# A mixture-of-experts decoder block: later keys, earlier input products, a norm for each batch entry, and two banks for the last sums

**Trace summary.** One profiled execution on the slowest core, in us unless ns is written; L12 is line 12 of the kernel. 1 busy time (PEld: TensorE's weight loads), 2 busy tenths in 40 slices (PEclk: granted clock), 3 DMA queues, 4 the chain that ended last, 5 costly groups with the idle time before them and its releaser, 6 DMA issues. The chain is left out here.

```text
span 293.5 us, 6669 instructions; the slowest of 8 cores (289.7 to 293.5 us)
## 1 busy us (share of the span) xinstructions
PE 268.0 (91%) x2717; PEld 222.6 (76%) x2717; DVE 189.0 (64%) x372; ACT 186.0 (63%) x320; POOL 166.0 (57%) x177
## 2 busy tenths in 40 slices
PE   1798786999999899999999999999988889999993
PEld 1577674878888788888888766776876567888882
DVE  3736699897568948473743736885868743764343
ACT  2692876869657678586858656786326746973550
POOL 3093694769998987969696808476806000560000
PEclk9979998999999999999999999999979766999998
DMA  6999968686767176656485740624000000000001
GB/s 140 310 314 305 342 167 246 190 257 181 258 203 249 53 284 232 194 178 216 159 269 174 256 146 3 215 74 147 0 2 2 1 2 0 3 2 0 2 0 37
DMA packets 24971, 42.66 MB, mean 145 GB/s; under 512 B 1842, under 2 KB 17260, under 8 KB 24940
## 3 DMA queue, kind: packets, MB, share of 16 engines
q1 hardware_dynamic: 24780, 42.10, 45.2%
q10 hardware_dynamic: 160, 0.14, 0.1%
HBM read 41.97 MB, written 0.26 MB: 144 GB/s over the span
## 5 line engine op out<-in xcount | busy, mean ns | idle before, releaser
L222 POOL TENSOR_TENSOR g_ws_split<-g_ws_raw,g_ws_split 128x512 bf16<-128x512 f32 x104 | 128.9, 1274 | 77.5 <-ACT g_ws_split L215 59.1
L922 PE MATMUL banks<-g_sh_zt,g_ws_split 128*128 128x256 bf16 x960 | 115.4, 276 | 6.5 <-DVE g_e_hg L982 4.9
L922 PEld LDWEIGHTS banks<-g_sh_zt,g_ws_split 128*128 128x128 bf16 x960 | 94.2, 99 | 20.5 <-DVE g_e_hg L982 6.6
L215 ACT ACTIVATE g_ws_split<-g_ws_raw 128x1024 bf16<-128x1024 f32 x72 | 71.9, 1055 | 2.1 <-DMA g_ws_raw<-in_L_xattn_Wkv 2.1
L941 PE MATMUL banks<-g_ws_split,g_e_hg 128*128 128x256 bf16 x576 | 70.9, 274 | 0.0
L941 PEld LDWEIGHTS banks<-g_ws_split,g_e_hg 128*128 128x128 bf16 x576 | 56.8, 99 | 7.2
L982 DVE TENSOR_TENSOR g_e_hg<-banks,g_e_hg 128x512 bf16<-128x512 f32 x48 | 33.0, 688 | 31.9 <-ACT g_e_hg L966 31.8
L976 DVE SCALAR_TENSOR_TENSOR banks<-banks,g_eb_col,g_e_acted 128x256 f32<-128x256 f32 x64 | 28.1, 485 | 26.3 <-PE banks L922 26.3
L966 ACT ACTIVATE g_e_hg<-banks 128x512 bf16<-128x512 f32 x48 | 28.6, 596 | 21.8 <-DVE banks L976 21.3
L960 ACT ACTIVATE g_e_acted<-banks,g_eb_col 128x256 f32<-128x256 f32 x64 | 26.8, 471 | 18.9 <-PE banks L922 18.9
L222 DVE TENSOR_TENSOR g_ws_split<-g_ws_raw,g_ws_split 128x2048 bf16<-128x2048 f32 x10 | 23.8, 2377 | 0.1
(11 more groups left out here) (273 smaller groups left out, 296.5 us busy)
## 6 DMA issues: line engine op xcount, KB each, us to landing
g_ws_raw<-in_L_ffn_W SPq DMA_DIRECT2D x22, 1024.0 KB, 5.5
g_ws_raw<-in_L_ffn_w SPq DMA_DIRECT2D x16, 512.0 KB, 4.2
g_ws_raw<-in_L_xattn_Wkv SPq DMA_DIRECT2D x4, 1024.0 KB, 8.3
g_ws_split<-in_L_ffn_W SPq DMA_DIRECT2D x2, 1024.0 KB, 17.8
g_ws_raw<-in_L_xattn_Wq SPq DMA_DIRECT2D x1, 1024.0 KB, 5.5
g_ws_raw<-in_L_xattn_Wout SPq DMA_DIRECT2D x1, 1024.0 KB, 5.4
dp_ctx<-in_ctx SPq DMA_DIRECT2D x1, 512.0 KB, 6.2
g_sh_x<-in_x SPq DMA_DIRECT2D x1, 256.0 KB, 3.0
```

The costliest lines, as they stand in the source:

```text
L215: act.activation(self.split[:, i % self.SPLIT, 0, cols], self.source(i)[:, cols], ACT.Copy).then_inc(self.s_high, 1)
L222: last = eng.tensor_tensor(self.split[:, i % self.SPLIT, 1, cols], self.source(i)[:, cols], self.split[:, i % self.SPLIT, 0, cols], ALU.su ...
L922: mm = pe.matmul(self.S.ps[:, bank, i * T:(i + 1) * T], self.in_weights(which, wp)[:, k, m * P:m * P + P], self.S.zt[:, ap, k, :], start=( ...
```

**Old kernel.**

| what | value |
|---|---|
| time, median of 3 runs | 294.84 us (294.55 to 296.29) |
| profiled execution | 295.25 us, span 293.5 us on its slowest core (all cores 289.7 to 293.5) |
| TensorE busy | 268.0 us, 91% of the span |
| VectorE, ScalarE, GpSimd busy | 64%, 63%, 57% |
| high part of a chunk, ScalarE | two of 1055 ns |
| low part of a chunk, GpSimd | four of 1274 ns |
| low part of a chunk, VectorE | one of 2377 ns |
| a ScalarE table load | 1283 ns |
| DMA, 7.3 us slices 2 to 5 of the span | 310, 314, 305 and 342 GB/s |

**Reference program.**

```
x = x + tanh(g_xattn[0]) * depool(layernorm(x), ctx, lens)       # L0: rmsnorm(x) @ W_in.T + b_in + picked decayed sums of rmsnorm(ctx)[:, :256]
x = x + tanh(g_ffn[0])   * moe0(layernorm(x))                    # 8 experts, hidden 1024: (silu(x W1 + b1) * (x W0 + b0)) W2 + b2, top 2 of 8
x = x + tanh(g_xattn[1]) * cross_attention(layernorm(x), ctx)    # 16 heads of 64; keys, values = ctx @ Wkv (512 x 2048); Wq, Wout; layernorm
x = x + tanh(g_ffn[1])   * block1(layernorm(x))                  # latent self-attention, then 8 experts, hidden 512: gelu(x w1 + b1) w2 + b2, top 2 of 8
```

**Modification.** The second key chunk is loaded behind the three chunks of the first expert, and its products, with the low pass of the first key chunk, are made between the units 2 and 3 of the experts. ScalarE copies the depool's operands ahead of the context and of chunk 0, and TensorE makes the depool's products ahead of all key products. The first experts' norm is made for each batch entry by itself, with its root on ScalarE (one more table each for Tanh and for Sqrt). Each of the first two expert chunks is split by GpSimd and VectorE, one half each. Eight fill matmuls (128 x 512) stand between the steps of the index work, where four stood behind it. Gate work on VectorE is spread over more units. In the last experts' sums each batch entry has a bank of its own in the last expert, so that one is added while the other is still made. Left out below are the renamed banks, the gate's split of one function into two, and declarations.

```diff
--- before.py
+++ after.py
...
-    KEYS, FFN0, VALUES = 0, HALVES, HALVES + 3 * E
+    KEYS, FFN0, VALUES = (0, 4), 1, HALVES + 3 * E
+    POOL_FIRST = {FFN0: 1, FFN0 + 1: 2, KEYS[0]: 3}
     Q, OUT, FFN1 = VALUES + HALVES, VALUES + HALVES + 1, VALUES + HALVES + 2
     N = FFN1 + E
 
     def __init__(self, c, A):
         rows = lambda m: m.rearrange("(k p) c -> p k c", p=P)
         context = lambda i, at: [rows(A["L1_xattn_Wkv"][2 * i * P:2 * (i + 1) * P, at:at + INNER])]
-        self.sources = [context(i, 0) for i in range(self.HALVES)]
-        for e in range(E):
-            self.sources += [[rows(A[n][e])] for n in ("L0_ffn_W1", "L0_ffn_W0", "L0_ffn_W2")]
+        expert = lambda e: [[rows(A[n][e])] for n in ("L0_ffn_W1", "L0_ffn_W0", "L0_ffn_W2")]
+        self.sources = [context(0, 0)] + expert(0) + [context(1, 0)]
+        for e in range(1, E):
+            self.sources += expert(e)
...
+    def expert(self, e):
+
+        first = self.FFN0 + 3 * e + (e > 0)
+        return first, first + 1, first + 2
+
+    def shared(self, i):
+
+        return i in (self.FFN0, self.FFN0 + 1)
+
     def on_vector(self, i):
 
-        if i < self.FFN0 + 3:
-            return i in (self.FFN0, self.FFN0 + 1)
-        if i < self.VALUES:
-            return (i - self.FFN0) % 3 == 2
-        return i == self.OUT
+        return i == self.OUT or any(i == self.expert(e)[2] for e in range(E))
...
+    def first_half_low(self, pool, i):
+        pool.wait_ge(self.s_high, 2 * i + 1)
+        self.low_part(pool, i, 0, self.WIDTH // 2, self.WIDTH // self.PIECES).then_inc(self.s_lowp, 1)
+
+    def second_half_low(self, dve, i):
+        dve.wait_ge(self.s_high, 2 * i + 2)
+        self.low_part(dve, i, self.WIDTH // 2, self.WIDTH, self.WIDTH // 2).then_inc(self.s_lowv, 1)
 
     def ready(self, eng, i):
 
-        mine = self.on_vector(i)
-        eng.wait_ge(self.s_lowv if mine else self.s_lowp, sum(self.on_vector(j) == mine for j in range(i + 1)))
+        if self.on_vector(i) or self.shared(i):
+            eng.wait_ge(self.s_lowv, sum(self.on_vector(j) or self.shared(j) for j in range(i + 1)))
+        if not self.on_vector(i):
+            eng.wait_ge(self.s_lowp, self.POOL_FIRST.get(i) or sum(not self.on_vector(j) for j in range(i + 1)))
...
+        row = lambda v: v.rearrange("(a n) -> a n", a=1)
         sp.dma_start(S.x[:, :, :], A["x"].rearrange("b p d -> p b d")).then_inc(S.s_x, 16)
+        sp.dma_start(self.rows[0:1, 0, :], row(A["L0_xattn_g_init"][0:D])).then_inc(self.s_rows, 16)
+        sp.dma_start(self.rows[0:1, 1, :], row(A["L0_xattn_b_in"])).then_inc(self.s_rows, 16)
         sp.dma_start(self.ctx[:, :, :], A["ctx_2048"].rearrange("b p d -> p b d")).then_inc(self.s_ctx, 16)
...
-            out = self.S.ps[:, self.OUTB, b * D:(b + 1) * D]
+            out = self.S.ps[:, self.OUTB[b], b * D:(b + 1) * D]
             pe.matmul(out, self.pick[:, b, :], self.cg[:, b, :], start=True, stop=False)
             for k in range(KD):
                 mm = pe.matmul(out, self.zT[:, b, k * P:k * P + P], self.winT[:, k, :], start=False, stop=(k == KD - 1))
-        mm.then_inc(self.s_out, 1)
+            mm.then_inc(self.s_out, 1)
...
-    def residual(self, dve):
+    def residual(self, dve, b):
         S = self.S
-        x = S.x[:, :, :].rearrange("p t d -> p (t d)")
-        dve.wait_ge(self.s_out, 1)
-        S.link(dve.scalar_tensor_tensor(out=x, in0=S.ps[:, self.OUTB, :], scalar=S.gates[:, 0:1], in1=x,
-                                                op0=ALU.mult, op1=ALU.add))
+        dve.wait_ge(self.s_out, b + 1)
+        S.link(dve.scalar_tensor_tensor(out=S.x[:, b, :], in0=S.ps[:, self.OUTB[b], b * D:(b + 1) * D], scalar=S.gates[:, 0:1],
+                                        in1=S.x[:, b, :], op0=ALU.mult, op1=ALU.add))
...
-    def keys(self, pe, i, low):
-
-
-        if low:
-            self.stream.ready(pe, Stream.KEYS + i)
+    def keys(self, pe, i, n):
+
+
+        wp, ap = PASSES[n]
+        if wp == 1:
+            self.stream.ready(pe, Stream.KEYS[i])
         else:
-            if i == 0:
-                pe.wait_ge(self.s_clo, NT)
-            pe.wait_ge(self.stream.s_high, 2 * (Stream.KEYS + i + 1))
-        for n, (wp, ap) in enumerate(PASSES):
-            if (wp == 1) != low:
-                continue
-            for m in range(MI):
-                for j in range(2):
-                    k, bank = 2 * i + j, self.KBANK + m // 2
-                    mm = pe.matmul(self.S.ps[:, bank, (m % 2) * T:(m % 2 + 1) * T],
-                                   self.stream.part(Stream.KEYS + i, wp, 2)[:, j, m * P:m * P + P], self.ctxT[:, ap, k, :],
-                                   start=(k == 0 and n == 0 and m % 2 == 0), stop=(k == KC - 1 and n == 2), skip_group_check=True)
-                if i == Stream.HALVES - 1 and n == 2 and m % 2 == 1:
-                    mm.then_inc(self.s_keys, 1)
+            pe.wait_ge(self.s_clo if ap == 1 else self.s_chi, NT)
+            pe.wait_ge(self.stream.s_high, 2 * (Stream.KEYS[i] + 1))
+        for m in range(MI):
+            for j in range(2):
+                k, bank = 2 * i + j, self.KBANK + m // 2
+                if i == 0 and n == 0 and m // 2 < NT and m % 2 == 0 and j == 0:
+                    pe.wait_ge(self.s_clo, m // 2 + 1)
+                if i == 0 and n == 0 and bank == Depool.ROWB[1] and m % 2 == 0 and j == 0:
+                    pe.wait_ge(self.s_unspread, 1)
+                mm = pe.matmul(self.S.ps[:, bank, (m % 2) * T:(m % 2 + 1) * T],
+                               self.stream.part(Stream.KEYS[i], wp, 2)[:, j, m * P:m * P + P], self.ctxT[:, ap, k, :],
+                               start=(k == 0 and n == 0 and m % 2 == 0), stop=(k == KC - 1 and n == 2), skip_group_check=True)
+            if i == Stream.HALVES - 1 and n == 2 and m % 2 == 1:
+                mm.then_inc(self.s_keys, 1)
...
-        if on_vector:
-            dve.wait_ge(self.s_var, NT)
-            S.inverse_roots(dve, self.rstd, self.mv[:, :, 1:2], LN_EPS, self.raw)
-        else:
-            dve.wait_ge(self.s_root, 1)
-            chain.link(dve.reciprocal(self.rstd[:, :], self.rstd[:, :]))
+        dve.wait_ge(self.s_root, 1)
+        chain.link(dve.reciprocal(self.rstd[:, :], self.rstd[:, :]))
...
+    def parted(self, e):
+
+        return e == E - 1 and not self.gated
+
+    def out(self, e, b):
+        bank = self.LASTB[b] if self.parted(e) else self.YB[e % 2]
+        return self.S.ps[:, bank, b * D:(b + 1) * D]
...
-        for i in range(2):
-            m = 2 * mp + i
-            for b in range(NT):
+        for b in range(NT):
+            for i in range(2):
+                m = 2 * mp + i
                 for j, (wp, ap) in enumerate(PASSES):
-                    mm = pe.matmul(self.S.ps[:, self.YB[e % 2], b * D:(b + 1) * D],
-                                   self.hg[:, n % self.SLOTS, ap, i * T + b * P:i * T + (b + 1) * P],
+                    mm = pe.matmul(self.out(e, b), self.hg[:, n % self.SLOTS, ap, i * T + b * P:i * T + (b + 1) * P],
                                    self.down_weights(weights, wp)[:, m, :],
-                                   start=(m == 0 and b == 0 and j == 0), stop=(m == self.hid_rows - 1 and j == 2),
-                                   skip_group_check=True)
+                                   start=(m == 0 and j == 0 and (b == 0 or self.parted(e))),
+                                   stop=(m == self.hid_rows - 1 and j == 2), skip_group_check=True)
+            if self.parted(e) and mp == self.pairs - 1 and b < NT - 1:
+                mm.then_inc(self.s_first, 1)
         if mp == self.pairs - 1:
-            mm.then_inc(self.stream.s_used, 1)
+            mm.then_inc(self.stream.s_used, 2 if self.gated and e == 0 else 1)
         elif self.gated and mp == self.pairs - 1 - self.LAG:
-            mm.then_inc(self.stream.s_used, 2)
+            mm.then_inc(self.stream.s_used, 3 if e == 0 else 2)
...
+            if self.parted(e) and b < NT - 1:
+                dve.wait_ge(self.s_first, 1)
+            else:
+                dve.wait_ge(self.stream.s_used, self.chunks(e)[2] + 1)
+            dve.scalar_tensor_tensor(out=S.x[:, b, :], in0=self.out(e, b),
...
-        n0 = Norm(S, stage("n0"), 0)
+        n0 = NormEach(S, stage("n0"), (0, 2))
...
-        AHEAD = Stream.FFN0 + 5
+        AHEAD = Stream.KEYS[1] + 3
...
-            for i in range(Stream.FFN0 + 2):
+            biases.load(sp)
+            W.load(sp, 0)
+            gate0.load(sp)
+            for i in range(1, Stream.N):
                 W.load(sp, i)
-            gate0.load(sp)
-            biases.load(sp)
-            for i in range(Stream.FFN0 + 2, Stream.FFN0 + 7):
-                W.load(sp, i)
-            cross.load(sp)
-            la.load(sp)
-            gate1.load(sp)
-            for i in range(Stream.FFN0 + 7, Stream.N):
-                W.load(sp, i)
+                if i == AHEAD + 4:
+                    cross.load(sp)
```

(195 more changed lines are left out.)

21 lines of the change are left out of this document (9 added, 12 removed).

**After the run.** New time over old: 0.9926, so faster.

| what | before | after |
|---|---|---|
| time, first 3 executions before; ratio | 294.84 us (294.55 to 296.29) | 0.9926 of before, 95% interval 0.9902 to 0.9949: about 292.7 us, 2.2 us less |
| 20 executions of each, median | 295.46 us (294.33 to 297.48) | 294.72 us; the 14 that the ratio compares: 293.87 us (291.70 to 295.70) |
| profiled execution | 295.25 us, cores 289.7 to 293.5 | 292.48 us, cores 286.5 to 290.8 |
| TensorE busy on the slowest core | 268.0 us, 91% | 269.4 us, 93% |
| granted clock, cores | 0.955 to 0.982 | 0.973 to 0.982 |

Slow executions and cores are left out: of the ratio six of the 20 executions of the kernel after (one of 327.4 us, with four cores at a granted clock of 0.81 to 0.82, and five of 296.1 to 297.0 us), and of the first four experiments the cores 0 to 3, at a granted clock of 0.93 to 0.95.

The account below looks back on a forecast made before the run. TensorE was taken as the bound once the experts run at full rate, so the change acts where it starves, in the first expert. 294.8 - 3.5 (start) - 0.8 (end) = 290.5 us, range 287.0 to 293.8.

Parts of the forecast that it names:

- Unit 4 at 49.0 to 49.5, 3.5 us won.: First expert: 184 matmuls at 0.109 us put unit 4 at 48.1 without waits, 49.0 to 49.5 with them, before 52.66.
- the wait of 1.3 us for the key copies: Before unit 4: TensorE waits about 1.3 us for the key copies, which share a bank with the first sum.
- The ends give 0.8 us.: End of kernel: one last sum, 0.48 us, leaves the chain; earlier cross attention statistics give some tenths; 0.8 us together.
- Behind unit 4 TensorE keeps its rate, so the gain is kept.: Behind 52.66 us: TensorE keeps its rate, so the 3.5 us won by unit 4 stay in the total.
- The rival named, a time of 297 us,: Start: ScalarE's table loads and copies delay the norm, GpSimd's low parts come late, unit 4 about 55; no own chance given.

Follow-up runs that it names:

- the first four experiments: Kernel after, each with one edit: first key chunk's low part first; small loads early; constants behind units 18 and 21; both late parts undone. Whole-kernel times not used.

**Why the prediction was wrong.**

The kernel became 2.2 us faster (0.74%, interval 0.51% to 0.98%; 1.6 us by the medians), where 4.3 us was forecast. More than that was won at both ends, 4.2 us and over 2 us at the median core, and 3.0 us were given back in the middle, where the forecast had nothing. The main cause is a block of small VectorE instructions, which TensorE has to wait for, and which became dearer. "Unit n" is below one of the units 0 to 31 of the first experts: 24 matmuls "up", and 12 "down" for an earlier unit.

*"Unit 4 at 49.0 to 49.5, 3.5 us won."* The first expert was rightly taken as the place where TensorE starves. Unit 4 starts at 47.8 us (median of the cores), 4.2 us earlier. The parts of that sum were less good, and their errors partly cancel. The first unit was put at 28 us, without a sum for it, and starts at 25.5. From there to unit 4 it takes 22.2 us and not 21 to 21.5: the wait of 1.3 us for the key copies did not come, and a wait of 1.7 us for GpSimd's half of a low part came within unit 0. Among the causes the order at the start is the one shown: the normed input is transposed 5.6 us earlier (26.97 and 21.35 us on the slowest cores). With the key pass, the context copies and the split of chunk 0 put ahead of the depool's products again, unit 0 starts 7.7 us later, and the kernel takes 301.68 us against 297.61 of the kernel before (one execution each); that experiment exaggerates, as it made the key pass wait as well. The late key products, 64 matmuls, stand between the first units without a wait, and the half clock that six of eight cores had between 44 and 54 us is gone. What the late second chunk and the halved low parts are worth by themselves was not tried.

*"The ends give 0.8 us."* They give over 2 us. With the last sums in one bank and the statistics behind the low part again, the stretch behind the first experts takes 1.9 to 3.1 us more on four cores: 70.1 to 71.5 us instead of 69.4 between the two groups of experts, and 5.4 instead of 4.9 at the end. Left out was that a shorter wait in the attention also keeps the clock up: four of the eight cores of the kernel before drop to 1.2 GHz near 213 to 216 us for 3.4 us, none after.

*"Behind unit 4 TensorE keeps its rate, so the gain is kept."* This is the step that failed. Units 4 to 16 took 51.0 us and now take 53.9 (median), up to 56.5 on the slowest core, the one that counts. The main cause is a block of small VectorE instructions, the constants of later stages, made when unit 12 has begun, which the change does not touch. Made behind units 18 and 21, they leave 50.1 to 50.8 us for the stretch on four cores, where it had been 52.8 to 56.1, and cost 0.7 to 1.0 us further on. The same move in the kernel before is worth 1.3 us, so half or more of the block's price of 2.7 to 5.9 us is new. It is not the early start by itself: with the old order of the start, and unit 0 at 33.2 us, the stretch still took 54.4 us. Three things made it so, read from the traces; the first was not tried by moving GpSimd's work:

- The block itself grew from 5.65 us on all cores to 6.27 to 7.26. GpSimd was idle for 1.1 us beside it before and subtracted for 3.5; now it is idle for 0.1 to 0.2 us and subtracts for 5.1 to 5.9, and a VectorE instruction of 0.17 us takes 0.82 when it meets a subtraction. On three cores the block starts as early within unit 12 as before; there it is 1.3 to 1.6 us longer, and TensorE's wait behind it grew by as much, from 0.76 to 2.1 to 2.4 us. The Trainium skill ("SBUF — State Buffer", section "SBUF: two separate sides") calls the port pair that GpSimd shares with some of VectorE's instructions an exclusive lock, which the first to start keeps for its whole instruction. The trace agrees: the 0.82 us CAST ends at 90.88, GpSimd's subtraction beside it at 90.86.
- VectorE comes to it with less in hand. On the five other cores the block starts 0.8 to 2.1 us later within unit 12, as ScalarE had been held by weights that came late (it waits 4.6 to 11.3 us for them on the eight cores, in the kernel before 0.9 us at most), and TensorE then waits 2.8 us. Issuing the small loads early brought the early start and a wait of 2.1 us to all four cores read. But freeing the first buffer 10 us earlier did not help.
- On four cores the clock falls to 1.2 GHz right behind this wait; twelve matmuls then take 2.47 us and not 1.48. The units 12 to 16 take 20.4 to 21.0 us with the fall and a wait of 2.8 us, and 19.3 and 19.4 with the same wait alone.

The third also tells in part why the time moved less than the typical core. The median of the cores' spans went from 292.0 to 288.1 us in the two profiles. But the time is that of the slowest core: in the 14 executions after, cores span 288.5 us at the median and the slowest 292.2, 3.6 us more. For the kernel before the cores of two executions are known, with 1.5 and 3.1 us between the median and the slowest core, so how far its spread was smaller stays open.

*The rival named, a time of 297 us,* was that GpSimd's late low parts hold unit 4 until 55 us. It did not come: TensorE waited for GpSimd only 1.7 us, within unit 0. That GpSimd would be a burden to VectorE, by what runs beside it and not by its results, was missing from the forecast.

**What to carry to other kernels.**

When the order of a start is changed, the engines meet each other at other points in the stage behind it: list the blocks of side work on every engine there, and ask how much lead that engine has when it gets there and what runs beside it. In this kernel small VectorE instructions had to be priced by what GpSimd does beside them. And with a time set by the slowest of eight cores, look at every core's stretch: here a wait of 2.1 us on some cores and of 2.8 us with a clock drop behind it on others cost the kernel close to its worst case.

**What the hardware showed that was not expected.**

- A wait of 2.8 us between dense matmuls was followed by 3.4 us at half of the full clock on three cores (3, 5 and 7) and not on two others (2 and 6), and a wait of 2.1 us on one core (1) and not on another (4), nor one of 2.4 us (0). With the same wait the fall cost 1.0 to 1.7 us. The row of core 5 of the kernel after from 95 to 99 us, where such a wait ends at 95.47 us, has a granted clock of 0.60 behind the busy times:

```profile
95.00:99.00 4.00, 3.53 (x18) 2.59 (x19) 4.00 (x4) 2.77 (x5) 4.00 (x3) 0.60 0.52 184
```

- Some of VectorE's small instructions were held by GpSimd and some were not. In the block of constants, on all cores of both kernels, every VectorE instruction that read two operands, and every CAST or TENSOR_SCALAR of 2 to 16 values per partition, that started while a GpSimd instruction ran (a subtraction of 1.15 us or a CAST of 0.6 to 0.7 us) ended 0.01 to 0.03 us behind the end of that instruction, after 0.20 to 1.16 us; the CAST and TENSOR_SCALAR instructions among them took 0.17 us where no GpSimd instruction ran. Those of one value per partition took 0.14 to 0.15 us whatever GpSimd did.
